# First attention: other counts of zero products, pass-1 scores one head further ahead, and the first temperature product ahead of head 12's scores

**Profiler page.** The page is one execution under the profiler, slowest core; times in us unless marked ns, Lnnn a source line. Parts: engine busy times, 40 slices in busy tenths (PEclk is TensorE's granted clock), DMA queues, the critical chain, the costliest instruction groups (busy, mean ns, idle before and its releaser), DMA issues.

```text
span 188.6 us, 3194 instructions; the slowest of 8 cores (185.2 to 188.6 us)
## 1 busy us (share of the span) xinstructions
PE 178.8 (95%) x1164; PEld 118.3 (63%) x1173; DVE 111.1 (59%) x287; ACT 116.5 (62%) x218; POOL 51.4 (27%) x70
## 2 busy tenths in 40 slices
PE   7899999999999999999999999999899999999992
PEld 2344444444445554557999996788777676646892
DVE  2289998796790310266222225597857667373894
ACT  4549889558855989665643666467766565515630
POOL 4049995899803000000677030000000000000000
PEclk9999999999859999999999999999999999999999
DMA  5969920000000600074630000035200000000000
GB/s 98 289 153 279 361 96 5 3 0 0 0 0 11 244 3 0 0 289 155 129 83 3 0 0 3 4 79 115 56 3 0 0 3 0 0 0 3 2 0 28
DMA packets 4119, 11.80 MB, mean 63 GB/s; under 512 B 488, under 2 KB 1800, under 8 KB 3464
## 3 DMA queue, kind: packets, MB, share of 16 engines
q1 hardware_dynamic: 4104, 11.60, 21.5%
HBM read 9.09 MB, written 0.13 MB: 49 GB/s over the span
## 4 chain that ended last, share of the span: by engine, by line
PE 78%; DVE 8%; ACT 6%; DMA 4%; issue 3%; SPq 0%; DVEq 0%
PE ps L117 18%; PE ps L106 15%; PE ps L1182 8%; PE ps L1444 6%; PE ps L624 5%; PE ps L1421 5%; PE ps L717 4%; PE ps L679 4%; DMA queries<-in_queries 4%; PE ps L1408 2%; PE ps L588 2%; PE ps L1409 1%; PE ps L598 1%; ACT L875 1%; PE ps L1725 1%
## 5 line engine op out<-in xcount | busy, mean ns | idle before, releaser
L117 PE MATMUL ps<-zeros 128*128 128x512 bf16 x174 | 48.1, 408 | 2.3 <-DVE zeros L1039 1.2
L117 PEld LDWEIGHTS ps<-zeros 128*128 128x128 bf16 x183 | 17.1, 103 | 24.0 <-issue 9.3
L937 ACT ACTIVATE e1all<-ps,minv 128x512 f32<-128x512 f32 x32 | 20.4, 694 | 7.3 <-DVE minv L1057 7.3
L106 PE MATMUL ps<-XnTp,W1p 128*128 128x256 f32 x150 | 21.7, 290 | 0.4 <-ACT XnTp L1211 0.3
L1510 ACT ACTIVATE e1all<-e1all,mn 128x768 f32<-128x768 f32 x16 | 15.0, 938 | 11.0 <-DVE mn L1601 10.8
L1057 DVE TENSOR_REDUCE minv<-ps 128x2 f32<-128x1024 f32 x16 | 19.4, 1216 | 3.7 <-PE ps L624 3.7
L1109 DVE BATCH_NORM_STATS2 bst<-e1all 128x6 f32<-128x512 f32 x32 | 20.5, 681 | 0.5 <-ACT e1all L937 0.2
L106 PEld LDWEIGHTS ps<-XnTp,W1p 128*128 128x128 f32 x150 | 18.8, 189 | 1.5 <-ACT XnTp L1211 0.8
L1217 ACT ACTIVATE e1all<-ps,late 128x256 f32<-128x256 f32 x32 | 12.5, 472 | 10.0 <-PE ps L106 10.0
L444 POOL TENSOR_TENSOR W1p<-W1raw,W1p 128x512 fp32r<-128x512 f32 (+1 forms) x10 | 15.5, 1545 | 0.8
L1182 PE MATMUL ps<-W,e1all 128*128 128x128 f32 x128 | 15.5, 276 | 0.0
(11 more groups left out here) (231 smaller groups left out, 303.3 us busy)
## 6 DMA issues: line engine op xcount, KB each, us to landing
W1raw<-in_eW SPq DMA_DIRECT2D x2, 1024.0 KB, 16.1
W<-in_eW SPq DMA_DIRECT2D x2, 1024.0 KB, 12.9
W1raw<-in_up SPq DMA_DIRECT2D x1, 1152.0 KB, 6.4
e1all<-in_wod SPq DMA_DIRECT2D x1, 832.0 KB, 7.9
e2all<-in_wqkv SPq DMA_DIRECT2D x1, 768.0 KB, 10.4
Kc<-e2all SPq DMA_DIRECT2D x2, 384.0 KB, 4.5
keys<-in_keys SPq DMA_DIRECT2D x1, 516.5 KB, 5.5
Kc<-Kc SPq DMA_DIRECT2D x1, 384.0 KB, 4.0
```

The costliest lines, as they stand in the source:

```text
L106: mm = nc.tensor.matmul(out, lhsT(i), rhs(j), start=(n == 0), stop=(n == len(PASSES) - 1))
L117: nc.tensor.matmul(t["ps"][:, bank, :], t["zeros"][:, 0:P], t["zeros"][:, :], start=True, stop=True)
L937: a = nc.scalar.activation(t["e1"][h % NE1ST][:, q, :], ps[:, 2 * (h % 2) + q, :], ACT.Exp, scale=-1.0, bias=t["minv"][h // GH][:, h % SID ...
```

**Timings so far.**

| | before |
|---|---|
| time, median of 3 runs | 190.62 us |
| time of the profiled execution | 190.42 us |
| its span, slowest core (core 6) | 188.6 us |
| span of the fastest core (core 5) | 185.2 us |
| mean granted TensorE clock, core 6 and core 5 | 0.982 and 0.997 |
| busy on core 6: PE, DVE, ACT, POOL | 178.8, 111.1, 116.5, 51.4 us |
| zero products of the whole kernel on core 6 | 174 recorded, 48.1 us |

**Task.**

```python
qk = einsum('bhqd,bhkd->bhqk', Q, K)          # 16 heads of width 8, 256 queries, 512 keys
scores = qk / sqrt(8)
mean_sim, max_sim = scores.mean((-2, -1)), scores.max(-1).mean(-1)
entropy_proxy = var(softmax(scores, -1), -1, ddof=1).mean(-1)
hidden = gelu(linear(stack([mean_sim, max_sim, entropy_proxy], -1), w1, b1))
hidden = gelu(linear(hidden, w2, b2))
t = exp(clip(linear(hidden, w3, b3), LOG_T_MIN, LOG_T_MAX))[..., None]
out = einsum('bhqk,bhkd->bhqd', softmax(qk / (2.0 * t), -1), V)
```

**Change tried.** The counts of zero products change, one zero product of 512 columns being one unit. Over heads 7, 8 and 9 WARM goes from 11, 7, 8 to 5, 5, 5; at heads 11, 12 and 13 from 4, 1, 1 to 2, 2, 2. In the block of the first temperature, 15 become 13. From head 11 on, score1 of head h+2 (instead of h+1) is issued at head h. On GpSimd the sums of the first group come ahead of the products of the key and query sums.

```diff
-WARM = (11, 5, 5, 3, 5, 3, 3, 11, 7, 8, 0, 4, 1, 1, 1, 4)
+WARM = (11, 5, 5, 3, 5, 3, 3, 5, 5, 5, 0, 2, 2, 2, 1, 4)
...
+    first_sums(pool, st, nc, t, s)
     features(pool, st, nc, t, s)
     pool.wait_ge(s["features"], 1)
-    first_sums(pool, st, nc, t, s)
...
     for h in range(H0):
-        if 1 <= h and h + 1 < H0 and h != GH + 3:
+        if 1 <= h < LAG:
             score1(h + 1)
+        elif LAG < h < H0 - 2:
+            score1(h + 2)
...
         if h == GH + 2:
 
-            keep_busy(nc, t, 2, 6)
+            keep_busy(nc, t, 4, 6)
+            temperature1(0)
             score1(h + 2)
-            keep_busy(nc, t, 2, 6)
-            temperature1(0)
-            keep_busy(nc, t, 3, 6)
+            keep_busy(nc, t, 1, 6)
             temperature2(0)
             keep_busy(nc, t, 5, 6)
             temperature3(0)
             keep_busy(nc, t, 3, 6)
         if LAG <= h < H0 - 1:
             if h > LAG:
-                keep_busy(nc, t, 4 if h == LAG + 1 else 3, 6)
+                keep_busy(nc, t, 3, 6)
             score2(h - LAG)
+            if h == LAG:
+                keep_busy(nc, t, 3, 6)
+                score1(h + 2)
         warm(h)
```

**Forecast.** TensorE's own order was taken as the limit from head 7 to head 9 of the first attention. From 190.6 us, 2.4 for zero products and about 1.2 for the clock came off, giving 187.0 us, range 183.8 to 189.8.

**Outcome.** Run time went down by 3.0%.

The changed kernel takes 184.75 us (median), against 190.62 us before: the ratio is 0.9697, with a 95% interval of 0.9668 to 0.9725. It is faster by 3.0%. Some executions, of before and after alike, take about 200 us and more, with one or more cores throttled far longer; the two medians count them, and from here on their times and those cores (mean clock under 0.95) are left out, which gives 184.59 to 184.82 us (median 184.67) for the changed kernel and 190.33 to 190.62 us (median 190.42) for the one before.

The account below looks back on a forecast made before the run.

Parts of the forecast that it names:

- the likeliest case: Clock dips stay on fewer cores or get shorter, worth about 1.2 us; the forecast was 187.0 us.
- the dip in the granted clock: Core 6's granted clock is 0.52 in the 7 us from 50 us on, costing about 3.4 us at most.
- clock term: Gain if the new order removes the dip behind heads 12 to 14: 3.4 us at most, about 1.2 us likeliest.
- rival case: TensorE idles more between scores: two dips of 3.4 us against 2.4 saved, about 195 us; slower by over 2%: 0.07.
- 11 x 0.22 = 2.4 us, nearly all of it reaches the end: Heads 7 to 9: 11 zero products removed save 2.4 us, as VectorE's two waits (2.1 us) are about as long.
- the scores one head further ahead: Exponentials still hold TensorE in order; nothing counted but less idle time at heads 12 to 15.
- the first temperature product: Goes ahead of head 12's scores, taking 0.7 us off the way to its GELU, already part of the same shift.
- if it goes everywhere, about 184.8 us: The clock dip disappears on all eight cores, giving about 184.8 us; if it stays, about 188.2.

**Why the prediction was wrong.**

**The clock, the step that failed.** The forecast was 187.0 us, and "within 2%" had a slightly higher chance than "faster". It rested on the guess that in the likeliest case the dip in the granted clock would stay on some cores or get shorter, worth only 1.2 us of its 3.4. It went on all: after the change none of 28 cores fell, where before 97 of 162 did. Two full zero products more, in the order of the kernel before, took away every fall by themselves and brought 189.97 to 187.5 us. So the whole clock term had to be counted, 2.5 us. A value in between was a poor guess, because the slowest core counts and one fallen core is enough: in one execution with narrow products added a single core of eight fell, and it took 190.82 us. The 13 executions of before beside the experiments, with three to eight fallen cores each, all took 189.68 to 190.6 us. In-between times do occur, though: with four zero products taken out of the changed kernel one execution, with two fallen cores, took 185.9 us and the others 187.19 to 187.84.

**Its cause.** The prediction placed the dip just behind TensorE's waits at heads 12 to 14 (ahead of the second-pass scores of heads 2 and 3), and in its rival case more idle time let the clock fall earlier. The waits stood at the right place but were not the cause. With the waits of the kernel before filled by products of 24 rows, TensorE recorded 2.00 busy of 2.00 us and its clock still fell from 1.00 to 0.50 (from 2.4 to 1.2 GHz), and the time stayed at 190.32 us, 1.0001 of before. With full products of 128 rows in the same places it was 187.5 us. In the changed kernel with one zero product less behind each of heads 12 and 13, TensorE waited 0.23 us and no core of 32 fell. What the falling stretches share is that few full products stand among the narrow scores (24 and 25 rows), and the change puts more of them there for the time it takes: 10 in 4.5 us, where it was 8 in 5.3 us, between the starts of the second-pass scores of heads 1 and 3. Part of that is the new order, which moves one head's pass-1 scores out of this stretch. Taking four of the changed kernel's products out again brought the falls back on 25 of 45 cores. What exactly the chip weighs stays open.

The page "TensorE: Matmul & The Clock Gate" of the Trainium skill says, in its Part 1 (the clock gate), that the clock is set by how busy the engine was of late. The traces agree that what ran before a fall matters, but busy time in the records does not tell it: the clock fell behind a stretch recorded as 100% busy. Its section on why this matters for kernels adds that a product over 32 rows takes the time of one over 128; the trace agrees, with 0.38 us for one over 24 rows and 0.39 for one over 128.

**The size of the clock term.** It was bounded by 3.4 us, as 7 us at 0.52 of the clock. It measured 2.6 us as the difference of the medians of fallen and other cores, and 2.5 us in the time. Where the rest of the 3.4 us stays is not followed; the idle time of TensorE there on a core at full clock, 0.19 of the 7 us on core 5, is too short to hold it.

**The removed products.** "11 x 0.22 = 2.4 us, nearly all of it reaches the end" was right: alone in the kernel before they took 2.25 us off a core at full clock, and put back into the changed kernel they cost 187.02 - 184.67 = 2.35 us. Its reading of the place was off by one head, though. It put 10 and 8 zero products ahead of the scores that VectorE waited for; they were the 11 of head 7 (10 recorded on that core) and the 7 of head 8, and the 3 products removed at head 9 come after both waits. With the 11 taken out alone, VectorE's two waits shrank from 2.09 to 0.47 us, 1.62 less, and ScalarE's wait ahead of the temperature's first GELU from 1.18 to 0.80 us; so part of the 2.25 us came by way of the temperature.

**The order.** The prediction counted nothing for the scores one head further ahead, since exponentials hold TensorE back, and nothing of its own for the first temperature product, which it took to save 0.7 us. That was an omission: the new order and later counts alone bring a core at full clock from 185.4 to 184.45 us, 0.95 us less, and against the old order with its waits filled the time is 187.5 - 187.02 = 0.5 us less. VectorE's three waits for scores of heads 13 to 15, 0.65 us together, are gone. The first GELU came 0.77 us earlier after head 9's row minimum, close to the 0.7 said, but the temperature's scale only 0.54 us earlier.

**The sum.** 2.5 for the clock, 0.5 for the order and 2.35 for the products are 5.3 us, and 189.97 - 184.67 is 5.3. That they agree is no test, as each is a step from one measured kernel to the next; the test is the 2.25 us of the products in the old order. Against the first executions of before it is 190.42 - 184.67 = 5.75 us; the other 0.45 lies between two occasions of the same kernel. The case "if it goes everywhere, about 184.8 us" met the measured time by luck: a clock term 0.9 too large made up for the missing order term and for this difference between the occasions. The rival, more idle time and earlier and longer falls, did not come: where VectorE had waited 2.1 us for TensorE, taking work from TensorE left it busy.

The main cause of the measured 3.0% is therefore two effects of like size: the clock that no longer falls on any core (2.5 us) and 11 zero products off the path between heads 7 and 9 (2.35 us).

**What to carry to other kernels.**

When the time is that of the slowest of several cores and some of them lose clock in the same stretch, price the loss as one term, from the spans of fallen and unfallen cores of the same runs (188.0 and 185.4 us here), and count nearly all of it as long as any core may fall: one of eight was enough for 190.82 us. Filler products are counted, not piled up: the 11 taken out behind heads 7 to 9 had only delayed the work behind them, while two more in the steps of heads 13 and 14, in time that TensorE would have waited, were worth 2.5 us. Fill with full-height products (all 128 rows), and read the granted clock after it: a filler of 24 rows looked just as busy in the profile here, and the time stayed at 190.32 us.

**What the runs showed of the hardware.**

TensorE's granted clock went from 1.00 to 0.50 while its records showed no idle time at all (2.00 busy of 2.00 us in each of three windows on core 6 of the kernel with narrow fillers), in a stretch where products of 24 or 25 rows took more of the time than those of 128 rows (2.97 and 1.39 us of the 4.36 us ahead of the fall on its core 2). The same program falls on some cores and not on others of one execution, with the same instructions before it (97 of 162 cores before); which ones changes from run to run (core 0 in 16 of 20, core 7 in 9 of 20). A product of 24 rows and 512 columns took 0.38 us, one of 128 rows 0.39 us; at half clock five full products took 2.31 us in place of 1.25.
